# Involution patches loaded by DMA from padded copies, group norm folded into weights and border rows, layer norm by a centring product

### Which function is being tuned?

```python
def _L0_conv_ref(x, w_reduce, b_reduce, w_span, b_span):      # K = 7, DIL = 2, PAD = 6, G = 8
    red = jnp.einsum('bchw,oc->bohw', x, w_reduce) + b_reduce[None, :, None, None]
    ker = jnp.einsum('bohw,ko->bkhw', red, w_span) + b_span[None, :, None, None]
    ker = ker.reshape(B, G, K * K, H, W)
    xp = jnp.pad(x, ((0, 0), (0, 0), (PAD, PAD), (PAD, PAD)))
    patches = jnp.stack([xp[:, :, i * DIL:i * DIL + H, j * DIL:j * DIL + W] for i in range(K) for j in range(K)], axis=2)
    patches = patches.reshape(B, G, Cg, K * K, H, W)
    out = jnp.einsum('bgckhw,bgkhw->bgchw', patches, ker)
    return out.reshape(B, C, H, W)
...
# x is [4, 128, 64, 64]; _gn: group norm, 32 groups of 4 channels; _ln_t: layer norm over the 128 channels
x = x + _L0_conv_ref(_gn(x), ...)
t = _to_tokens(x)
t = t + _L1_attn_ref(_ln_t(t), ...)      # windows of 64 tokens, 4 heads
t = t + _L1_ffn_ref(_ln_t(t), ...)       # spectral filters, 4 gated experts
x = _from_tokens(t, x)
```

### Which lines change?

The host now also hands each core the zero-padded windows of its image, 4 units of 4 pairs of block rows, each 100 pixels by 16 blocks x 128 channels in float32 (819 KB a pair, 13.1 MB in all), of the raw image. DMA loads them straight into the window buffer, of which there is now one slot for each of the 8 block rows. The strips, the transposes of windows and their copies out of PSUM go. The group norm's scale is multiplied into the reducing weights and its mean goes into their bias; inside the involution the mean is taken off by nine extra contraction rows (3 kinds of row by 3 of column), whose tap sums GpSimd makes (`taps_within`) and whose values it spreads (`spread_means`). ScalarE copies out five of the eight groups of kernels, VectorE three, and PSUM holds three of them in place of two. The layer norm is a product with identity minus average, a square, a product with the average, a root, a reciprocal and a multiplication, all with channels on partitions. The cosines move to other rows of the loop.

```diff
+KINDS = 9
+ROWS = WINP + KINDS
+MEAN_SCALE = 64.0
...
-        strip = sb("strip", [P, STRIPS, 8, GRID, 10], on=stP)
-
-        red = sb("red", [KROWS, 2, 16 * BLKS], F16, on=stP)
...
-            win = sb("win", [WINP, 2, 8, P], on=st1)
+            ROUND = 8
+            win = sb("win", [ROWS, ROUND, 8, P], on=st1)
+            means = sb("means", [KINDS, P], on=st1)
...
+            squares = wide[:, 0:2 * CH].rearrange("p (s c) -> p s c", s=2)
+            spread = wide[:, 2 * CH:4 * CH].rearrange("p (s c) -> p s c", s=2)
...
-            psW = ps("psW1", [P, 2, 2 * CH], st1)
+
+            FILLS = 3
+            psW = ps("psW1", [P, FILLS, 2 * CH], st1)
             psM = ps("psM1", [P, 2, CH], st1)
-            psX = ps("psX1", [P, 2 * CH], st1)
-
-            psR = psW[:].rearrange("p s (h i c) -> p (s h) i c", h=2, i=TILES)[:, 0:3]
-
-            BY_SCALAR = (5, 7)
-            normed_s, offset_s = sem("ln_normed_s"), sem("ln_offset_s")
-
-            def normed_by(c):
-                if c in BY_SCALAR:
-                    return normed_s, BY_SCALAR.index(c) + 1
-                return normed, sum(n not in BY_SCALAR for n in range(c + 1))
-
-
-            def columns_bank(c):
-                return psX[:, 0:CH] if c in BY_SCALAR else psW[:, 1, CH:2 * CH]
+
+            psV = psW[:].rearrange("p s (h c) -> p (s h) c", h=2)
+            psA = psV[:, 4].rearrange("p (t c) -> p t c", t=4)
+            CENTRES, SPREADS, SPARE = 3, 2, 5
...
-            COSINES = ((6, 7), (0, 1, 2), (0, 1, 2, 6))
-
-            MADE = ((), (), (), (0, 1), (2, 3), (4, 5), (6,), (7,))
-
-
-            def shifted(b, d):
-                return 4 * b + d, b + d // 4, d % 4
-
-
-            FIRST, LAST = (0, 1, 3, 7), (7, 1, 0, 7)
-
-            def strip_parts(u):
-                return (FIRST, (1, 6, 0, 10), LAST) if u else (FIRST, (1, 3, 0, 10))
-
-            def tokens(u, first, n, col, cols):
-                at = u // 2 * IMG + u % 2 + 2 * (4 * first - 3 + col)
-                return bass.AP(X, at, [[B * T, P], [8, n], [2 * IMG, 32], [2, cols]])
+            COSINES = ((2, 4, 6), (0, 2, 4), (0, 2, 4))
+
+            MADE = ((), (), (0, 1), (2,), (3, 4), (5,), (6, 7), ())
+            BY_SCALAR = (0, 2, 3, 5, 6)
...
-                    for n in range(2 * M_CHUNKS):
-
-                        for pair in range(NE // 2):
-                            if n >= RAW:
-                                sp.wait_ge(weighed, 2 * (n - RAW) + pair + 1)
-                            sp.dma_start(raw[:, n % RAW, 2 * pair:2 * pair + 2], m_raw[:, n // 2, n % 2, 2 * pair:2 * pair + 2]).then_inc(raw_in[n % RAW], 16)
+                    def load_windows(u, q):
+                        if u:
+                            sp.wait_ge(o_mm, 4 * (u - 1) + q + 1)
+                        pair = win[:, 2 * q:2 * q + 2].rearrange("p r n c -> p (r n c)")
+                        sp.dma_start(pair[KINDS:KINDS + 96], windows[u, q, 0:96]).then_inc(win_in[q], 16)
+                        sp.dma_start(pair[KINDS + 96:ROWS], windows[u, q, 96:WINP]).then_inc(win_in[q], 16)
+
+                    def load_matrices(k):
+                        n, pair = k // 2, k % 2
+                        if n >= RAW:
+                            sp.wait_ge(weighed, k - 2 * RAW + 1)
+                        sp.dma_start(raw[:, n % RAW, 2 * pair:2 * pair + 2], m_raw[:, n // 2, n % 2, 2 * pair:2 * pair + 2]).then_inc(raw_in[n % RAW], 16)
+
+                    load_windows(0, 0)
+                    load_windows(0, 1)
+                    for k in range(2 * RAW):
+                        load_matrices(k)
+                    load_windows(0, 2)
+                    load_windows(0, 3)
+                    for row in range(8 * UNITS):
+                        u, r = row // 8, row % 8
+                        for k in weighs_at(row):
+                            if k + 2 * RAW < WEIGHS:
+                                load_matrices(k + 2 * RAW)
+                        if r % 2 and u + 1 < UNITS:
+                            load_windows(u + 1, r // 2)
...
+                    def taps_within():
+                        steps = [0]
+
+                        def link(ins):
+                            steps[0] += 1
+                            ins.then_inc(within_step, 1)
+                            pool.wait_ge(within_step, steps[0])
+
+                        def at(offset, *dims):
+                            return bass.AP(wide, offset, [[2 * BLKS * P, KROWS], *dims])
+
+                        pool.wait_ge(span_found, 1)
+                        src = LATER + 512
+                        rows7 = ([TAPS, GC], [1, KS])
+                        part = by_both
+                        link(nc.gpsimd.tensor_tensor(at(part, [21, GC], [KS, 3], [1, KS]), at(src, [TAPS, GC], [KS, 3], [1, KS]),
+                                                     at(src + 4 * KS, [TAPS, GC], [KS, 3], [1, KS]), ALU.add))
+                        part7 = [21, GC], [1, KS]
+                        link(nc.gpsimd.tensor_tensor(at(part, *part7), at(part, *part7), at(part + KS, *part7), ALU.add))
...
+                        pool.wait_ge(span_found, 3)
+                        link(nc.gpsimd.tensor_scalar(within, within, span_m[0:KROWS, 3:4], 1.0 / MEAN_SCALE, ALU.mult, ALU.mult))
+                        link(nc.gpsimd.tensor_copy(within_hi, within))
+                        link(nc.gpsimd.tensor_scalar(within16, within_hi, low_row[0:KROWS], None, ALU.mult))
+                        link(nc.gpsimd.tensor_tensor(within16, within16, within, ALU.add))
+                        pool.wait_ge(tap_zero, 2)
+                        pitch = 2 * 2 * BLKS * P
+                        halfs = wide[:].bitcast(F16)
+                        for kind in range(KINDS):
+                            (first_i, step_i), (first_j, step_j) = (((0, 1), (3, 0), (3, 1))[n] for n in (kind // 3, kind % 3))
+                            dst = taps[:, :, :, kind].rearrange("p g (i j) -> p g i j", j=4)
+                            src = within16.rearrange("p (g i j) -> p g i j", i=KS, j=KS)
+                            src = src[:, :, first_i:first_i + 4] if step_i else src[:, :, first_i:first_i + 1].to_broadcast([KROWS, GC, 4, KS])
+                            src = src[:, :, :, first_j:first_j + 4] if step_j else src[:, :, :, first_j:first_j + 1].to_broadcast([KROWS, GC, 4, 4])
+                            nc.gpsimd.tensor_copy(dst, src).then_inc(within_ready, 1)
+
+
+                    def spread_means(rows, kind):
+                        for col, columns in enumerate((slice(0, 1), slice(1, 7), slice(7, 8))):
+                            dst = win[0:KINDS, rows, columns]
+                            n, m = rows.stop - rows.start, columns.stop - columns.start
+                            src = means[:].rearrange("p (r n c) -> p r n c", r=1, n=1).to_broadcast([KINDS, n, m, P])
+                            at = 3 * kind + col
+                            nc.gpsimd.tensor_scalar(dst, src, ident[0:KINDS, at:at + 1], None, ALU.mult).then_inc(mean_rows, 1)
...
-                    strips(0)
+                    taps_within()
+                    pool.wait_ge(mean_row, 1)
+                    spread_means(slice(0, 1), 0)
                     for i in range(NE):
                         one_hot(i)
                     hard_gate()
-                    strips(1)
+                    spread_means(slice(1, 4), 1)
+                    spread_means(slice(4, 7), 1)
+                    spread_means(slice(7, 8), 2)
                     angles()
-                    for u in range(UNITS):
-                        for j in range(u * M_CHUNKS // UNITS, (u + 1) * M_CHUNKS // UNITS):
-                            expert_sum(j, 0)
-
-                            if j % 2 and u + STRIPS < UNITS:
-                                strips(u + STRIPS)
-                            expert_sum(j, 1)
+                    for j in range(M_CHUNKS):
+                        expert_sum(j, 0)
+                        expert_sum(j, 1)
...
+                    nc.tensor.matmul(psM[0:3 * CR, 1, P:P + B], wrT[:], dstat[:, 1], start=True, stop=True).then_inc(stats_mm, 1)
...
-                    def windows(b, d, r):
-                        u, _, cl = shifted(b, d)
+                    def involve(u, r):
                         if r == 0:
-                            pe.wait_ge(strip_ready, 3 * u + 3)
-                        flat = strip[:, cl % STRIPS].rearrange("p n r c -> p n (r c)")
-                        for half in range(2):
-                            n = 2 * (8 * u + r) + half
-                            if n >= 2:
-                                pe.wait_ge(t_out, n - 1)
-                            for nb in range(4 * half, 4 * half + 4):
-                                last = nc.tensor.transpose(psX[0:WINP, nb * P:(nb + 1) * P], flat[:, nb, 40 * r:40 * r + WINP], ident[:])
-                            last.then_inc(t_mm, 1)
...
-                    def to_rows(c):
```

(155 more changed lines are left out.)

443 lines of the change are left out of this document (200 added, 243 removed).

### What does the profiler show before the change?

How to read it: one execution, slowest core, us unless ns; L and a number is a source line. 1 busy time by engine, 2 the same in 40 slices (tenths; PEclk the granted TensorE clock), 3 DMA queues, 4 the chain that set the end, 5 groups by cost and what they waited for, 6 DMA issues and landing times.

```text
span 478.8 us, 15835 instructions; the slowest of 8 cores (471.7 to 478.8 us)
## 1 busy us (share of the span) xinstructions
PE 411.4 (86%) x6243; PEld 323.6 (68%) x6243; DVE 336.8 (70%) x558; ACT 285.1 (60%) x451; POOL 146.9 (31%) x162
## 2 busy tenths in 40 slices
PE   0578878887768889897679997999999999999987
PEld 0466766776657565565544345888888888888876
DVE  3874796877684678879867867777777777777712
ACT  0265767767535657474658925666666666666612
POOL 7139998796400561111226860000000000000000
PEclk9999989999999989899999998999999999999999
DMA  5400243433000008989894665899899999996002
GB/s 123 173 1 25 75 129 92 114 97 109 4 4 21 5 1 248 277 248 300 175 192 153 207 190 134 137 179 182 157 171 167 163 165 181 168 158 96 1 8 81
DMA packets 51832, 61.18 MB, mean 128 GB/s; under 512 B 6094, under 2 KB 44592, under 8 KB 49456
## 3 DMA queue, kind: packets, MB, share of 16 engines
q1 hardware_dynamic: 51184, 60.15, 55.7%
q10 hardware_dynamic: 576, 0.01, 0.1%
HBM read 40.23 MB, written 19.92 MB: 126 GB/s over the span
## 4 chain that ended last, share of the span: by engine, by line
PE 53%; issue 5%; ACT 5%; DVE 4%; POOL 0%; DVEq 0%; ACTq 0%; POOLq 0%
PE psZT L1701 27%; PE psS L1681 5%; PE psZT L1681 3%; PE psS L1565 2%; PE psZT L1211 2%; PE psZT L1722 2%; PE psZT L1467 2%; PE psZT L1498 1%; PE psS L1451 1%; PE psZT L1484 1%; ACT shared L1846 1%; PE psZT L1415 1%; PE psZT L1433 1%; PE psZT L1422 1%; PE psS L1623 1%
## 5 line engine op out<-in xcount | busy, mean ns | idle before, releaser
L1701 PE MATMUL psZT<-shared,M 128*128 128x256 f16 x1152 | 142.0, 274 | 0.7 <-DVE shared L2165 0.6
L1701 PEld LDWEIGHTS psZT<-shared,M 128*128 128x128 f16 x1152 | 112.7, 98 | 15.5 <-issue 1.4
L2165 DVE SCALAR_TENSOR_TENSOR shared<-psS,scales,shared 128x1024 f16<-128x1024 f32 x64 | 82.0, 1283 | 30.6 <-ACT shared L1903 30.4
L1903 ACT ACTIVATE shared<-psS,scales 128x1024 f16<-128x1024 f32 x64 | 71.1, 1114 | 44.9 <-PE psS L1681 44.9
L2165 DVE SCALAR_TENSOR_TENSOR shared<-psZT,scales,shared 128x1024 f16<-128x1024 f32 x32 | 41.1, 1284 | 14.7 <-ACT shared L1903 14.6
L1903 ACT ACTIVATE shared<-psZT,scales 128x1024 f16<-128x1024 f32 x32 | 35.7, 1114 | 20.2 <-PE psZT L1681 20.2
L743 ACT ACTIVATE win<-psX 100x512 f32<-100x512 f32 x64 | 34.8, 592 | 17.4 <-PE psX L610 17.4
L1376 POOL TENSOR_SCALAR_AFFINE_SELECT shared<-shared 64x1024 f32<-64x1024 f32 x16 | 19.4, 1211 | 77.1 <-ACT shared L1757 76.3
L610 PE MATMUL psX<-weights,strip 128*100 128x128 f32 x256 | 35.2, 280 | 4.2 <-ACT win L743 3.2
L944 DVE COPY wide<-psW 100x1024 f32<-100x1024 f32 (+1 forms) x32 | 33.7, 1085 | 6.9 <-PE psW L594 6.7
L1681 PE MATMUL psS<-filt_room,U 96*128 96x256 f16 x256 | 38.2, 272 | 0.0
(11 more groups left out here) (253 smaller groups left out, 726.0 us busy)
## 6 DMA issues: line engine op xcount, KB each, us to landing
filt<-filt_room SPq DMA_DIRECT2D x16, 768.0 KB, 7.9
filt_room<-filt SPq DMA_DIRECT2D x48, 256.0 KB, 7.1
raw<-m_raw SPq DMA_DIRECT2D x32, 256.0 KB, 2.9
filt_room<-filt SPq DMA_DIRECT2D x48, 128.0 KB, 6.3
ufreq<-shared SPq DMA_DIRECT2D x48, 128.0 KB, 2.3
U<-ufreq SPq DMA_DIRECT2D x48, 128.0 KB, 3.4
U<-ufreq SPq DMA_DIRECT2D x48, 64.0 KB, 4.0
X<-x SPq DMA_DIRECT2D x4, 512.0 KB, 11.6
```

Source lines behind the costliest of these rows:

```text
L1701: last = nc.tensor.matmul(psZ[:, s, 0:2 * XS], M[:, mh, q, k * P:(k + 1) * P], Y[:, s, yh, q, 2 * k:2 * k + 2].rearrange("p r x -> p (r x) ...
L1903: nc.scalar.activation(dst, src, ACT.Copy, scale=scales[:, 0:1]).then_inc(y_hi, 1)
L2165: nc.vector.scalar_tensor_tensor(out=low, in0=src, scalar=scales[:, 0:1], in1=high, op0=ALU.mult, op1=ALU.subtract).then_inc(y_lo, 1)
```

### What were the times without the change?

| | |
|---|---|
| time, median of 3 runs | 481.56 us (477.77 to 484.18) |
| span of the profiled execution, slowest core | 478.8 us |
| its cores | 471.7 to 478.8 us, granted clock 0.985 to 1.000 |
| busy in the whole span | PE 411.4, DVE 336.8, ACT 285.1, POOL 146.9 us |
| first involution product | at 41.4 us |
| reductions L575 (PE, 32 of them) | 9.4 us busy |
| expert weighing L755 (ACT, 64 of them) | 28.6 us busy |
| kernels copied out L944 (DVE, 24 whole ones) | 28.6 us busy, 1218 ns each |
| stage 40 to 124 us | ACT 57.5, DVE 58.4, POOL 69.9, PE 69.1 us busy of 84 |
| DMA in 20 to 40 us | share 0.01 |
| DMA in 60 to 120 us | share 0.37 to 0.39, 106 to 110 GB/s |
| attention's first products | at 153.6 us |

### Did it help?

The edit cost 10.5% of the run time.

The changed kernel takes 533.07 us (529.45 to 534.45, four runs) against 482.87 us (477.77 to 484.64, four runs) for the kernel before: a ratio of 1.1045, with a 95% interval of 1.096 to 1.113. It is 50 us slower, where 459 us and in the worst case 484 us had been forecast.

What follows compares the result with a forecast made beforehand. TensorE's order was taken to set the pace up to 153 us; first unit to 72 us, two to 108, last to 121, norm 8: 129 against 152, 22 us less, the rest unchanged. Predicted 459 us, 448 to 473.

Steps and rivals of the forecast that it cites:

- the first kernels start little changed: Start of the kernel: GpSimd's tap sums fit its old idle 12.66 us, so the first involution starts at 42 us.
- The spreading of the means: GpSimd, ahead of the angles: spreading 8192 columns takes some 11 us, where 3.6 us of strips stood.
- The tap sums: GpSimd, before the first kernels: by estimate 15 us, fitting into its old idle 12.66 us.
- the end of the angles: GpSimd: the angles, which took from 39.91 to 56.0 us, should now end near 64 us.
- TensorE's stop: First unit, row 2: VectorE wants the angles near 48 us, so TensorE stops for some 10 us.
- not the limit: DMA: 13.1 MB of windows beside 8.4 MB of expert matrices need an estimated 75 us of transfer, which does not bound.
- The rest of the norm: After the last unit with its norm's products ends at 121 us: the rest of the norm takes 8 us, to 129.
- The gain: TensorE, up to 153 us: removing the transposes of windows saves 35.2 us busy and 4.2 us waited.
- the busy times of the remaining products: TensorE keeps 35.8 us for the involution, 24.5 for the kernels and about 10 for the reductions.
- 30, 18, 18 and 13: Lengths of the four units: first from 42 to 72 us, two to 108, last with its norm's products to 121.
- The strongest way to the other side: Stage before the attention: expert sums and windows queue, GpSimd slows, the stage ends at 155 us; kernel 484 us.

### Why was the prediction wrong?

The involution works on the padded image in four units, one after another, each with its kernels and its products.

**What was right.** It was right that TensorE's transposes would go and the first kernels start little changed (first involution product at 40.8 us against 41.4, forecast 42), that GpSimd would delay the angles and stop TensorE in the first unit, and that the load of windows would fit into the DMA's total time. The forecast failed in its prices. The three things that cost most were a term priced at half, a resource priced by its total and not by who shares it, and an instruction not priced at all.

**The main cause of the slowdown** is three separate losses, which outweigh what the transposes had cost. Each was shown by leaving its source out: GpSimd's spreading of the means (21.7 us less without it), the window loads of the later units (16.3 us less), and VectorE's reciprocals in the norm (19.2 us less). With all three left out the kernel runs at 0.972 (0.950 to 0.994) of the kernel before and no longer at 1.1045 (1.096 to 1.113).

**The spreading of the means, priced at 11 us, took 20.4.** The mean's rows are written by GpSimd, 8192 columns in all, 7168 of them just ahead of the angles from which VectorE makes its cosines. The forecast took the rate of the old strips, 3.62 us for 2368 columns on 128 partitions or 1.5 ns a column. The 7168 columns, on only 9 partitions, took 20.4 us, and all 8192 took 23.8, 2.9 ns a column; an instruction of 2304 columns took 6.1 us. The tap sums before them, put at 15 us with no row behind the figure, ran for some 18 us (13.4 to 32 us) and delayed the rest by another 2.3. The forecast put the end of the angles at 64 us and TensorE's stop at 10 us. They were 75.5 and 21.3 us, the first unit took 48.6 us in place of 26.2, and without the spreading 31.1.

**The transfers were held to be "not the limit" because the bytes fit.** They did fit: the share of the 16 engines was 0.68 to 0.86 between 80 and 140 us. But TensorE's own code comes by DMA too, 16 KB for every 256 of its instructions, which here are 125 to 127 records of products with their weight loads. In the five longest stops such a load began 0.9 to 3.0 us after the last product, where in the kernel before it had begun 0.9 to 2.0 us ahead of it; in the three longest all 16 engines were full until it began (share 0.92 to 1.01). That made gaps of up to 5.7 us in the middle of block rows, 27.2 us of wait between 89 and 178 us; without the later windows' loads the wait fell to 9.7 us, and the later three units took 66.5 us in place of 88.1. That the code load waits behind the windows' transfers is inferred from these starts, the full engines and that run. Cutting the rows of the windows from 8 to 2 KB took a quarter off the wait (20.5 us in place of 27.2, averages of eight cores) and moved the time to 529.5 us, within its uncertainty. So long rows are a part of what holds the code back; what makes up the larger part is open.

**The rest of the norm, priced at 8 us, took 22.9 us, and it slowed the last unit too.** The layer norm's last part runs behind the fourth unit. The forecast gave it 8 us without any term for VectorE. The old norm took a reciprocal of 4 values a partition a chunk, 0.16 us. With all channels on partitions it takes one of 512 values, 3345 ns, eight times; with the multiplication VectorE needs 4.0 us a chunk, and TensorE's products waited 8.9 us for it between 155 and 200 us. Without the reciprocals the tail took 9.1 us and the last unit 23.6 in place of 29.7.

**The gain, priced at 39 us of TensorE's time, was smaller, because the products that stay became slower.** The forecast carried over the busy times of the remaining products, 26.7 and 19.5 us. They became 32.6 and 28.4, 14.8 us more, while the granted clock between 40 and 160 us fell to 0.50 to 0.69 in every stretch of 20 us, from 0.91 to 1.00. Shorter gaps did not bring it back: with the three losses left out the clock was 0.54 to 0.67 between 60 and 120 us, and the units took 24.4, 22.4, 18.9 and 19.4 us, where the forecast had 30, 18, 18 and 13. When 64 products of 128 columns a unit were put back as mere fillers, the clock was 1.00 again and the real products lost about a quarter of their busy time (54 to 42 ns for a kernel's, 16.4 to 11.7 for an involution's). This points to the work on TensorE that the change took away as what had also held the clock up. Whether its width or the time that it filled did so was not separated: the fillers took twice the time of the transposes they stood for (0.27 us and not 0.14 a product), brought TensorE from 73 to 86% busy to 96 to 100%, and closed most of its gaps.

**The strongest way to the other side, 484 us,** named expert sums and windows behind each other's waits. GpSimd's sums of the experts' matrices were not what held the stage: without the spreading the later units did not lengthen, and GpSimd waited 35.2 us for ScalarE between 89 and 178 us. That the windows' transfers could cost time was named there; that they would hold up TensorE's code was not. The size was far off because the three losses sit in different stretches and add up.

The rest of the kernel, unchanged, took 332.4 us against 325.2 on the slowest cores, but 325.0 against 323.1 as the average of eight. So most of these 7 us is a difference between single cores; no run tells its cause.

### What carries over to other kernels?

Before work is moved from TensorE to the DMA, look at what else uses the same engines: TensorE's code streams through them, and a program of thousands of small products needs a new block every few microseconds. Price each new instruction by its columns for one partition, not by its data: nine partitions cost GpSimd more a column here than 128 had in another form (2.9 against 1.5 ns), and a reciprocal that was cheap on four columns sets the pace on 512. And when much of TensorE's work is taken out of a stage, reckon what stays at the half clock as well, and see whether the forecast still holds.

### What did the runs show of the hardware?

- VectorE's reciprocal of 128x512 float32 took 3345 ns, 6.5 ns a column; the multiplication of the same size with one operand in PSUM took 692 ns. The Trainium skill, "VectorE: DVE Perf Modes", section "First, the fixed hardware budget", says that the reciprocal is an iterative division with a repeat count of 8. That it took 4.8 times the multiplication's time agrees with an operation that is repeated; how the time is made up, the trace does not show.
- GpSimd's product of a broadcast row with one value a partition took 6.1 us for 9x2304 float32 and 1.2 us for 9x384; the strips' form, with two operations, had taken 2.5 us for 128x1920. Which of the differences makes the cost was not separated.
- TensorE's code came in loads of 16,384 bytes, 0.9 to 1.5 us of transfer each, one for 256 of its instructions. Where TensorE stopped for one, it went on 2.4 to 2.9 us after the load's start, in both kernels. With full DMA engines the load itself began up to 3.0 us after the last product. With window rows of 2 KB in place of 8 KB the waits for code fell from 27.2 to 20.5 us (average of eight cores, three units).
- Small products (32 and 64 columns) at 73 to 86% busy ran at a granted clock of 0.54 to 0.67; with products of 128 columns between them, at 96 to 100% busy, it was 1.00, from 41.5 us to behind the start of the attention. The kernel before had 0.91 to 1.00 at 80 to 85% busy, with its transposes of 128 columns among the small products.
